# Scaling and rounding of the feed-forward's gated rows by two ScalarE operations, with a new order for the second pass

### What is the reference?

```python
def _weight_quant(w):
    scale = 1.0 / jnp.clip(jnp.mean(jnp.abs(w)), 1e-05)
    wq = jnp.clip(jnp.round(w * scale), -1.0, 1.0) / scale
    return w + jax.lax.stop_gradient(wq - w)

def _act_quant(x):
    scale = 127.0 / jnp.clip(jnp.max(jnp.abs(x), axis=-1, keepdims=True), 1e-05)
    xq = jnp.clip(jnp.round(x * scale), -128.0, 127.0) / scale
    return x + jax.lax.stop_gradient(xq - x)

def _bitlinear(x, w):
    return jnp.einsum('bsi,oi->bso', _act_quant(x), _weight_quant(w))
...
gate = jax.nn.silu(_bitlinear(x, w_gate))     # 256 -> 1024
up = _bitlinear(x, w_up)                      # 256 -> 1024
return _bitlinear(gate * up, w_down)          # 1024 -> 256
```

### Which lines change?

VectorE keeps the maximum and the small per-row scales of `hq`. The two operations over 1024 values move to ScalarE as two Identity activations, the second of which adds -MAGIC and writes bf16; the upper clip at 127 is left out of them. The last two of VectorE's small operations no longer wait for each other. In `fq` one small operation a sequence goes. `ORDER` and `AHEAD` of pass B are replaced.

```diff
-    "B": ("303232331303231030120310322321303033312131331212320130213111122013221223021132020133002211"
-          "03230210203310200012131202230101001022032012010101"),
+    "B": ("333101332320211321033220030121333111113023212330223320233211220312021120231320012012011300"
+          "21000310302310122001320123012030232031010110320132"),
...
-AHEAD = {"A": (8, 4, 1, 0), "B": (21, 21, 30, 32), "C": (13, 6, 7, 1), "D": (28, 33, 6, 14)}
+AHEAD = {"A": (8, 4, 1, 0), "B": (30, 26, 32, 32), "C": (13, 6, 7, 1), "D": (28, 33, 6, 14)}
...
+                    elif kind == "hq":
+
+                        t = step[3]
+                        flat = hid[s][:].rearrange("p a b -> p (a b)")
+                        ck.wait("scale_ready", step)
+                        ck.tell(act.activation(flat, flat, ACT.Identity, scale=qsc[s][:, t, 11:12], bias=rounding[:, 0:1]),
+                                "hid_rounded", step)
+                        if t > 0:
+                            ck.wait("hqT_ready", ("hT", att, s, t - 1))
+                        ck.wait("hid_rounded", step)
+                        ck.tell(act.activation(hq[s][:], flat, ACT.Identity, bias=rounding[:, 1:2]), "hq_ready", step)
...
-                        link(ck, dve.tensor_scalar(qsc[s][:, :, 5:6], qsc[s][:, :, 1:2], wq_inv[:, 1:2], 1.0 / QMAX,
-                                                   ALU.mult, ALU.mult))
-                        ck.tell(dve.tensor_tensor(qsc[s][:, :, 6:7], qsc[s][:, :, 4:5], qsc[s][:, :, 5:6], ALU.mult),
-                                  "xq_ready", step)
+                        ck.tell(dve.scalar_tensor_tensor(out=qsc[s][:, :, 6:7], in0=qsc[s][:, :, 4:5], scalar=wq_up[:],
+                                                         in1=qsc[s][:, :, 1:2], op0=ALU.mult, op1=ALU.mult), "xq_ready", step)
...
-                        link(ck, dve.tensor_scalar(q[:, 11:12], q[:, 9:10], q[:, 6:7], QMAX, ALU.mult, ALU.mult))
-                        link(ck, dve.tensor_scalar(q[:, 10:11], q[:, 8:9], wq_inv[:, 2:3], 1.0 / QMAX,
-                                                   ALU.mult, ALU.mult))
-                        link(ck, dve.tensor_scalar(flat, flat, q[:, 11:12], MAGIC, ALU.mult, ALU.add))
-                        if t > 0:
-                            ck.wait("hqT_ready", ("hT", att, s, t - 1))
-                        ck.tell(dve.tensor_scalar(hq[s][:], flat, MAGIC, QMAX, ALU.subtract, ALU.min), "hq_ready", step)
-                        ck.wait("hq_ready", step)
+                        dve.tensor_scalar(q[:, 11:12], q[:, 9:10], q[:, 6:7], QMAX, ALU.mult, ALU.mult)
+                        ck.tell(dve.tensor_scalar(q[:, 10:11], q[:, 8:9], wq_inv[:, 2:3], 1.0 / QMAX,
+                                                  ALU.mult, ALU.mult), "scale_ready", step)
+                        ck.wait("scale_ready", step)
```

More of the change, by code:

```diff
@@ L259, in signals @@
         "xT": ["xT_ready"],
-        "fq": ["dve_step"] * 8 + ["xq_ready"],
+        "fq": ["dve_step"] * 7 + ["xq_ready"],
         "xqT": ["xqT_ready"],
         "gu": ["tanh_ready", "gated", "hid_ready"],
-        "hq": ["dve_step"] * 6 + ["hq_ready"],
+        "hq": ["dve_step"] * 3 + ["scale_ready", "hid_rounded", "hq_ready"],
         "hT": ["hqT_ready"],
@@ L383, in build @@
         power = sb("power", [P, QT * H])
+        rounding = sb("rounding", [P, 2])
+        wq_up = sb("wq_up", [P, 1])
         twice = sb("twice", [P, S])
@@ L415, in _ @@
                 pool.memset(ones_b[:], 1.0)
+                pool.memset(rounding[:, 0:1], MAGIC)
+                pool.memset(rounding[:, 1:2], -MAGIC)
                 pool.memset(power[:], -0.5).then_inc(setup_pool, 1)
@@ L454, in _ @@
                 link(dve.reciprocal(wq_inv[:], small[:, 6:9]))
+                link(dve.tensor_scalar(wq_up[:], wq_inv[:, 1:2], 1.0 / QMAX, None, ALU.mult))
                 for i, q in enumerate((wg, wu, wd)):
```

### What does the profiler show before the change?

The page is one execution under the profiler, slowest core; times in us unless marked ns, Lnnn a source line. Parts: engine busy times, 40 slices in busy tenths (PEclk is TensorE's granted clock), DMA queues, the critical chain, the costliest instruction groups (busy, mean ns, idle before and its releaser), DMA issues. The chain is left out here.

```text
span 6938.8 us, 142816 instructions
## 1 busy us (share of the span) xinstructions
PE 5833.5 (84%) x54914; PEld 3891.8 (56%) x54914; DVE 5421.7 (78%) x12498; ACT 3827.0 (55%) x7089; POOL 2562.4 (37%) x2572
## 2 busy tenths in 40 slices
PE   6999999688888888886999999999239889898987
PEld 4666666355554545454666666666126666666665
DVE  6888888588888888886777777777668878787786
ACT  5777777345454545453556556556325555555554
POOL 0121121122222222222444543534126566566655
PEclk9999999788888888888999999999669999999999
DMA  1111111100000000000000100100100000000000
GB/s 57 44 41 50 41 43 42 31 20 24 20 24 20 24 20 24 20 18 28 29 28 22 33 28 22 33 26 23 38 19 25 28 18 26 18 28 22 23 28 12
DMA packets 140391, 194.38 MB, mean 28 GB/s; under 512 B 25809, under 2 KB 63697, under 8 KB 139345
## 3 DMA queue, kind: packets, MB, share of 16 engines
q1 hardware_dynamic: 139728, 185.26, 8.6%
HBM read 113.03 MB, written 72.18 MB: 27 GB/s over the span
## 5 line engine op out<-in xcount | busy, mean ns | idle before, releaser
L1085 DVE TENSOR_REDUCE Dmp<-pj 128x2 f32<-128x512 f32 x1024 | 647.2, 684 | 145.0 <-PE pj L800 143.1
L1085 DVE TENSOR_REDUCE Amp<-pj 128x2 f32<-128x512 f32 x1024 | 644.2, 682 | 118.4 <-PE pj L800 118.3
L1085 DVE TENSOR_REDUCE Cmp<-pj 128x2 f32<-128x512 f32 x1024 | 643.3, 684 | 89.9 <-PE pj L800 89.3
L938 ACT ACTIVATE Dpr<-st 128x512 f32<-128x512 f32 x1024 | 528.9, 604 | 276.0 <-PE st L735 275.0
L938 ACT ACTIVATE Apr<-st 128x512 f32<-128x512 f32 x1024 | 528.7, 602 | 274.1 <-PE st L735 272.4
L938 ACT ACTIVATE Cpr<-st 128x512 f32<-128x512 f32 x1024 | 529.5, 606 | 250.6 <-PE st L735 249.2
L1020 POOL TENSOR_SCALAR Bve<-Bmv 128x2 f32<-128x2 f32 x128 | 29.4, 229 | 1345.8 <-DVE Bmv L1152 1345.8
L996 POOL TENSOR_TENSOR Dnrm<-Dnrm,power 128x32 f32<-128x32 f32 x64 | 348.6, 5447 | 162.4 <-DVE Dnrm L1063 162.4
L1020 POOL TENSOR_SCALAR Ave<-Amv 128x2 f32<-128x2 f32 x64 | 14.7, 230 | 1018.7 <-DVE Amv L1152 1018.7
L938 ACT ACTIVATE Bpr<-st 77x512 f32<-77x512 f32 x512 | 262.0, 593 | 191.7 <-PE st L735 191.1
L735 PE MATMUL st<-Dq,Dk 32*128 32x256 f32 x4096 | 346.6, 418 | 22.4 <-DVE Dq L1092 11.8
(11 more groups left out here) (310 smaller groups left out, 16000.7 us busy)
## 6 DMA issues: line engine op xcount, KB each, us to landing
Ax0T<-in_xT SPq DMA_DIRECT2D x64, 256.0 KB, 2.9
Ax<-in_x SPq DMA_DIRECT2D x64, 256.0 KB, 3.3
x_A_scratch<-Ax SPq DMA_DIRECT2D x64, 256.0 KB, 2.0
Bx<-x_A_scratch SPq DMA_DIRECT2D x64, 256.0 KB, 2.9
x_B_scratch<-Bx SPq DMA_DIRECT2D x64, 256.0 KB, 2.0
Cx<-x_B_scratch SPq DMA_DIRECT2D x64, 256.0 KB, 2.9
x_C_scratch<-Cx SPq DMA_DIRECT2D x64, 256.0 KB, 2.1
Dx<-x_C_scratch SPq DMA_DIRECT2D x64, 256.0 KB
```

Of the source, the lines that this page charges most:

```text
L938: ck.tell(act.activation(dst, st[bank][0:n, :], ACT.Exp, scale=HD ** -0.5), "probs_ready", step)
L1085: ins = dve.tensor_reduce(dst, src, AX.X, ALU.max, negate=True)
```

### How fast was the old version?

| | before |
|---|---|
| time, median of 3 (range) | 6939.03 us (6937.77 to 6943.97) |
| the profiled execution: its time | 6940.81 us |
| its span | 6938.8 us |
| PE / DVE / ACT / POOL busy over the span | 84% / 78% / 55% / 37% |
| mean granted clock of TensorE | 0.923 |

### What happened to the run time?

The edit hardly moved the run time (-0.34%).

The changed kernel takes 6914.64 us (median of 6 runs, 6908.64 to 6928.15) against 6938.4 us (6933.05 to 6945.82) for the kernel before in the same comparison: a ratio of 0.9966, 95% interval 0.9954 to 0.9977. It is faster by 24 us, where 160 us were forecast. The profiled execution took 6928.15 us, its span is 6926.0 us.

What follows compares the result with a forecast made beforehand. VectorE was taken to bound pass B; 3.1 us less of it a sequence would give 199 us over 64 sequences, of which 2.5 us a sequence, 160 us, was taken as kept: 6780 us, range 6710 to 6870 us.

Steps and rivals of the forecast that it cites:

- VectorE bounds pass B: Pass B, 1800 to 3100 us: VectorE is the bound, busy 1125 of 1300 us (87%), against TensorE 82% and ScalarE 51%.
- What leaves VectorE, 3.1 us a sequence or 199 us: Pass B: wide operations of 754 + 694 ns twice a sequence, 2.90 us, plus 228 ns in fq; 64 sequences give 199 us.
- The 228 ns a sequence counted for `fq`: In fq, pass B: one VectorE operation of 228 ns a sequence goes, counted within the 3.1 us.
- What ScalarE gets, 4.1 us a sequence: Pass B: four operations over 1024 values at 1024 ns each; ScalarE rises to 19.1 us a sequence, still least busy of three.
- That 2.5 us a sequence would be kept: Pass B: of the 3.1 us full gain a sequence, 2.5 us stays after latency, 160 us in all.
- That latency and ScalarE's line would cost little: Rounded rows in pass B need a ScalarE hop and some 2 us instead of 1.45 us; roundings can delay the tanh.
- strongest way to the other side: Pass B: long activations delay exponentials and tanh, 4 us more waiting a sequence, about 6995 us; slower by over 0.2%: 0.06.
- That a fuller TensorE would get its clock back: Pass B: TensorE at 92% busy, as in pass C at clock 1.00, regains its clock from 0.88, binding only in places.

### Why was the prediction wrong?

The prediction was 6780 us (6710 to 6870), a gain of 160 us: 3.1 us less of VectorE a sequence in pass B, of which 2.5 us would be kept, times 64 sequences. Measured were 6914.64 us, a gain of 24 us (ratio 0.9966, interval 0.9954 to 0.9977). The direction was right, the size wrong by more than five times.

**The main cause.** The new order of pass B puts the load of stream 2 behind the store of stream 3 in the line of SyncE, which issues the transfers, and the product k that needs it soon after. Once a turn of four sequences TensorE waits about 5 us for the transfer, and VectorE waits for TensorE. With that one load moved ahead of the store, and nothing else, the kernel took 6803.74 us, 111 us less than the changed kernel, and with all four loads moved ahead 6803.02 us. In the kernel before, with all four loads moved ahead, nothing changed (ratio 0.9998, interval 0.9989 to 1.0007). With this wait gone, the time lies inside the range given, 23 us above the forecast, though not in the way forecast: some 100 of the 135 us come from 15 turns shorter by 6.5 to 6.9 us, where 10 us a turn were forecast, and the rest from the two ends of the pass, which had no term of their own.

**VectorE bounds pass B: borne out in part.** It was the fullest engine, busy 87% of the time from 1800 to 3100 us, but 11.7 us less of it a turn shortened no turn until the wait for the load was gone, and then by some 7 us.

**What leaves VectorE, 3.1 us a sequence or 199 us: nearly right.** Its busy time over the span fell from 5421.7 to 5231.1 us, 191 us. The two wide operations are 128 times 1.448 us, 185 us. The 228 ns a sequence counted for `fq` did not come: from 1800 to 3100 us the new operation takes 486 ns on average (some of them over 1 us) where the two that it replaces took 228 and 165 ns.

**What ScalarE gets, 4.1 us a sequence: too small.** The row used for it was an operation that reads bf16 in PSUM, 1024 ns. The new ones read f32 in SBUF and take 1233 and 1148 ns, 4.8 us a sequence or 305 us; ScalarE's busy time rose by 291 us. With the rounding to bf16 done twice, 142 us more of ScalarE, the changed kernel took 6987.04 us, 72 us more, so this engine's time is not free even in the new order. The Trainium skill, in ScalarE: Activation LUTs, "Step-by-step: what each stage is for", the paragraph on the free affine, has scale and bias applied to every input element in one fused operation with a single rounding. The trace agrees as far as one ACTIVATE does the scaling together with its constant; the single rounding is shown by no run here.

**That 2.5 us a sequence would be kept: this step failed.** It took VectorE's idle time as fixed at 3.9 us a sequence and took 0.6 us off for the hop to ScalarE. The order, which the change replaces, was put at nothing, without a reason. In steady state nothing was kept: a turn of four sequences lasted 116.3 us before and after (means of 13 turns: 116.1 and 117.0 us), with VectorE busy 11.7 us less and idle 11.7 us more. With the load moved it lasts 109.2 to 109.6 us, 1.6 to 1.7 us less a sequence than before. What is still short of the 3.1 us stands beside two further waits of TensorE for VectorE, once a turn each, 8.5 us before the transposition of `fq`'s rows and 5.1 us for a bank: several streams have their feed-forwards close together there, and VectorE works through three maxima in a row while TensorE stands in the longer wait, and through two in the shorter. That these waits are the cause of the rest is not shown. That these two could be ordered away was not tried. The wait for the load could have been read ahead of the result: decoding the digits gives the store at step 2, the load at step 8 and its k at step 16.

**That latency and ScalarE's line would cost little: holds at most in the new order.** There VectorE's wait for the tanh grew only from 23.1 to 35.6 us between 1800 and 3100 us. With the new operations in the old order the kernel took 7344.7 us, 404 us above the kernel before. The prediction's strongest way to the other side, 6995 us, was this mechanism with 4 us more of waiting a sequence; in that run VectorE was idle 13.5 us a sequence, 9.6 us more than before (495.5 us of 1300 at 142 us a turn). The order shipped with the change keeps most of it away. With the new order and the old operations it took 7120.68 us, 180 us above. Each half is a loss by itself and only both together are a gain, so the worth of the operations could not be added up without the order.

**That a fuller TensorE would get its clock back: half right.** The granted clock in the stretch rose from 0.88 to 0.91, and to 0.92 and 0.94 in one turn of each of the two kernels without the wait for the load, but TensorE was not fuller: 76% busy instead of 82%. What raised the clock is not shown.

### What carries over to other kernels?

Where engines walk one common order of steps, a change of that order is to be read step by step like a change of code, and the DMA queue is one of the engines: here a load behind a store went out only when the store's data were ready. When busy time leaves the bounding engine and the period stays, compare one period of both kernels, take the engine's longest wait, and follow it to what its releaser was waiting for; here VectorE's wait for TensorE led to TensorE's wait for a transfer. Operations and the order that comes with them are best tried in all four combinations before a gain or loss is put down to either.

### What did the runs show of the hardware?

A wait of TensorE cost more than its length. Granted clock (the third number from the end of a row) by stretch in the changed kernel, the second with the 4.98 us of waiting, the third right after it:

```profile
2095.00:2103.00 8.00, 7.08 (x54) 5.11 (x53) 6.17 (x17) 7.18 (x11) 4.37 (x7) 1.00 0.05 19
2103.00:2108.60 5.60, 0.68 (x4) 0.25 (x2) 2.38 (x6) 2.42 (x4) 2.40 (x2) 0.78 0.81 252
2108.60:2113.70 5.10, 5.04 (x32) 4.07 (x34) 0.00 (x0) 2.77 (x5) 0.00 (x0) 0.58 0.00 1
2113.70:2122.00 8.30, 7.30 (x70) 6.06 (x66) 4.60 (x13) 4.68 (x9) 3.40 (x4) 1.00 0.00 0
```

The clock falls from 1.00 (2.4 GHz) during the wait, and the products that follow run at 0.58, for the most part at the lower level (1.2 GHz): sixteen products of `down` take 3.05 us, and 1.91 us in the kernel with the loads moved ahead, where no wait stood before them and the clock was 1.00. From the start of k to the end of `down` it took 4.99 instead of 2.94 us, so the wait of 4.98 us cost 7.0 us. This agrees with the Trainium skill, TensorE: Matmul & The Clock Gate, Part 1: The HAM clock gate, "What's actually happening", by which the array's clock is throttled to half rate according to how busy TensorE has lately been.

The same values cost more on ScalarE than on VectorE, in the mean of one operation: 1233 ns against 754 ns for the scaling of 128x1024 f32, 1148 ns against 694 ns for the rounding to bf16.
